# Four graph and attention layers on eight cores: the order of attention's transposes, mixings and scores on TensorE, and where the graph scores stand

**Profile.** How to read it: one execution, slowest core, us unless ns; L and a number is a source line. 1 busy time by engine, 2 the same in 40 slices (tenths; PEclk the granted TensorE clock), 3 DMA queues, 4 the chain that set the end, 5 groups by cost and what they waited for, 6 DMA issues and landing times.

```text
span 377.3 us, 9507 instructions; the slowest of 8 cores (376.1 to 377.3 us)
## 1 busy us (share of the span) xinstructions
PE 360.5 (96%) x3738; PEld 321.0 (85%) x3738; DVE 273.1 (72%) x693; ACT 178.3 (47%) x420; POOL 128.7 (34%) x154
## 2 busy tenths in 40 slices
PE   7999999999999999999799999999999998899996
PEld 7889898998998889898778878978977887789975
DVE  3964643527767868878758768659999898969493
ACT  2545735544664373563526346236353626161552
POOL 3121221044562634243512101105255366353740
PEclk9999999999999999999999999999999999999999
DMA  7997602200210200110200220200200000100002
GB/s 190 239 173 199 228 1 64 64 1 3 64 63 2 65 3 2 64 31 35 65 2 0 65 62 3 64 2 1 64 0 3 1 2 3 43 2 37 9 2 85
DMA packets 9404, 18.90 MB, mean 50 GB/s; under 512 B 1936, under 2 KB 6544, under 8 KB 9360
## 3 DMA queue, kind: packets, MB, share of 16 engines
q1 hardware_dynamic: 9072, 18.04, 16.8%
q10 hardware_dynamic: 288, 0.26, 0.3%
HBM read 16.72 MB, written 1.57 MB: 48 GB/s over the span
## 4 chain that ended last, share of the span: by engine, by line
PE 62%; DVE 15%; issue 7%; POOL 7%; ACT 5%; DMA 2%; SPq 1%; DVEq 0%; POOLq 0%; ACTq 0%
PE psum L667 22%; PE psum L664 18%; PE psum L685 3%; PE psum L627 3%; DVE s_sb L1453 3%; DVE v_x L1422 2%; PE psum L774 2%; PE psum L829 2%; PE psum L736 2%; DMA mask<-masks 2%; POOL y L486 2%; PE psum L699 2%; POOL y L484 2%; POOL s_sb L494 2%; ACT p_T L1111 1%
## 5 line engine op out<-in xcount | busy, mean ns | idle before, releaser
L667 PE MATMUL psum<-w_hi,h_hi 128*128 128x384 f32 x240 | 86.2, 360 | 2.3 <-DVE turned_or_lin L1541 1.2
L664 PE MATMUL psum<-h_hi,w_hi 128*128 128x256 f32 x288 | 84.0, 292 | 2.3 <-DVE x_all L1530 0.7
L664 PE MATMUL psum<-h_lo,w_hi 128*128 128x256 f32 x288 | 80.8, 283 | 0.0
L664 PE MATMUL psum<-h_hi,w_lo 128*128 128x256 f32 x288 | 80.7, 283 | 0.0
L667 PE MATMUL psum<-w_lo,h_hi 128*128 128x384 f32 x240 | 80.4, 336 | 0.0
L667 PE MATMUL psum<-w_hi,h_lo 128*128 128x384 f32 x240 | 80.2, 335 | 0.0
L664 PEld LDWEIGHTS psum<-h_hi,w_hi 128*128 128x128 f32 x288 | 54.9, 190 | 10.4 <-issue 7.0
L664 PEld LDWEIGHTS psum<-h_lo,w_hi 128*128 128x128 f32 x288 | 54.7, 191 | 0.1
L664 PEld LDWEIGHTS psum<-h_hi,w_lo 128*128 128x128 f32 x288 | 54.7, 191 | 0.1
L667 PEld LDWEIGHTS psum<-w_hi,h_hi 128*128 128x128 f32 x240 | 44.9, 188 | 10.4 <-issue 5.8
L667 PEld LDWEIGHTS psum<-w_hi,h_lo 128*128 128x128 f32 x240 | 45.1, 188 | 0.1
(11 more groups left out here) (141 smaller groups left out, 696.2 us busy)
## 6 DMA issues: line engine op xcount, KB each, us to landing
w_raw<-w_all SPq DMA_DIRECT2D x16, 576.0 KB, 3.8
rows_all<-v_all SPq DMA_DIRECT2D x15, 192.0 KB, 8.8
w_raw<-w_all SPq DMA_DIRECT2D x9, 192.0 KB, 7.6
out<-x_all SPq DMA_DIRECT2D x8, 192.0 KB, 1.9
x_all<-x_in SPq DMA_DIRECT2D x3, 384.0 KB, 10.3
adjq<-adjs SPq DMA_DIRECT2D x1, 256.0 KB, 6.3
adjt<-adjs SPq DMA_DIRECT2D x1, 256.0 KB, 8.0
adj_n<-adjs SPq DMA_DIRECT2D x1, 256.0 KB, 9.0
```

Source lines behind the costliest of these rows:

```text
L664: mm = nc.tensor.matmul(dst, w[:, s_, c, o * P:(o + 1) * P], h[:, c, 0:GT], start=(k == 0), stop=(k == 3 * C - 1))
L667: mm = nc.tensor.matmul(dst, h[:, c, row:row + P], w[:, s_, c], start=(k == 0), stop=(k == 3 * C - 1) and F.i < LAST)
```

**Timings so far.**

- time, three runs: 378.8, 379.52, 407.6 us, median 379.52
- profiled execution: its own time, span of the slowest core: 379.09 us, 377.3 us
- spans of the 8 cores: 376.1 to 377.3 us
- TensorE matmul busy: 360.5 us (96%)
- VectorE, ScalarE, GpSimd busy: 273.1, 178.3, 128.7 us
- TensorE busy in 120 to 190 us (att1), 190 to 261 us (first gcn and into the second): 66.41 of 70, 70.37 of 71 us
- TensorE and VectorE busy in 261 to 303 us (end of gcn): 40.24 and 38.44 of 42 us
- TensorE busy in 303 to 377 us (att3): 66.55 of 74 us
- starts of the two halves of graph mixing part 0, then of part 1: 206.58, 206.96, then 207.54 us
- starts of `a_score` of t = 0 in two successive att1 iterations: 140.39 and 156.30 us (chain and timeline)

**Task.**

```python
h = relu(layernorm(x))                       # x: 128 graphs x 64 nodes x 384
x = x + gnn(h, adj, L0...)                   # L0: 2 layers
h = relu(layernorm(x)); x = x + att1(h, adj) # L1: masked attention, 12 heads of 32
h = relu(layernorm(x)); x = x + gcn(h, adj)  # L2: 2 layers
h = relu(layernorm(x)); x = x + att3(h, adj) # L3: attention with an output product

# L0, each of 2 layers (temper = sqrt(384))
m_left, m_right = h @ W_left.T, h @ W_right.T
u = (h @ m_left.T / temper) * upper_and_diagonal(adj) + (h @ m_right.T / temper) * adj_tri.T
e = exp(u) * adj
ctx = (e / (sum(e) + 1e-10)) @ (h @ W_lin.T + b_lin)
h = relu((ctx - mean) / (std + 1e-3) * ln_a + ln_b)

# L1
q, k, v = h @ Wq + bq, h @ Wk + bk, h @ Wv + bv      # split in 12 heads
s = where(adj > 0, q @ k.T / sqrt(32) + beta * adj, -9e15)
out = softmax(s) @ v                                 # per head

# L2, each of 2 layers
a = softmax(h @ h.T / temper) * adj
attn = a / (sum(a) + 1e-10)
ctx = (attn * upper) @ (h @ Wl.T + bl) + diag(attn) * (h @ Ws.T + bs) + (attn * lower) @ (h @ Wr.T + br)
h = relu(layernorm(ctx) * g + beta)

# L3
a = softmax((q @ k.T) * 384**-0.5 + adj)             # q, k, v as in L1, 12 heads
out = (a @ v) @ Wo.T + bo
```

**Modification.** TensorE's order of work changes in every attention iteration. In att1 both turnings of p and the turning of h stand together after the six first projections, then come both value projections, then both mixings and both scores. In att3 the turnings stand closer together, both mixings and both scores follow each other, and both output products come last. For this, p turned of t = 1 is kept in the idle buffer `lin`, the values of odd groups in the idle `z_all` (set to zeros and ones once for each attention phase by GpSimd), the two mixings have banks 6 and 7, the scores of t = 0 and t = 1 lie side by side in banks 2 to 5, and h turned moves to banks 3, 4 and 7 while attention runs. `biased` of t = 0 now waits for the scores of both t, since they share banks. In gcn iterations `c_score` of F moves from behind the second projection to between the two parts of the mixing. The orders of VectorE, ScalarE and GpSimd follow. In att1, ScalarE's copies of the last two column projections (`a_keep(F, 4, 5)`) now come after both `a_keep_p` and after the copies of h turned. In gcn, VectorE's order changes too: the maximum of the scores comes first, and the statistics, additions to x and weight parts of some groups move. The number of matmuls, copies and bytes stays.

The core of the diff:

```diff
         pp = [psum[:, b, :] for b in (0, 1)]
-        s_bank, ob = psum[:, 2:6, 0:C * S], psum[:, 7, :]
-        h_bank = psum[:, 2:2 + C, 0:GT]
-        tp = (psum[:, 6, 0:4 * P], psum[:, 5, 0:2 * P])
-        TP_PAIRS = (range(0, 4), range(4, PAIRS))
+        TURNED_P = (((psum[:, 5, 0:2 * P], range(4, PAIRS)), (psum[:, 6, 0:4 * P], range(0, 4))),
+                    ((psum[:, 2, 0:4 * P], range(0, 4)), (psum[:, 5, 2 * P:4 * P], range(4, PAIRS))))
         SCORE = 5
...
+
+        def h_bank(F, c):
+
+            return psum[:, (3, 4, 7)[c] if (F + -1).att and (F + -1).i >= 0 else 2 + c, 0:GT]
+
+        def scores_of(t):
+
+            return psum[:, 2:6, t * C * S:(t + 1) * C * S]
+
+        def turned_p(t):
+
+            if t == 0:
+                return p_T[:]
+            return lin[:].rearrange("p t f -> p (t f)")[:, 0:PAIRS * P].rearrange("p (i q) -> p i q", q=P)
+
+        def values(g, t):
+
+            if g.par == 0:
+                return v_x[:, t]
+            own = z_all[:].rearrange("p g t f -> p (g t f)")[:, 0:T * 2 * PAIRS * (2 * HD + 2)]
+            return own.rearrange("p (t a i d) -> p t a i d", t=T, a=2, i=PAIRS)[:, t]
 
...
 
+            def set_values(n):
+
+                own = z_all[:].rearrange("p g t f -> p (g t f)")[:, 0:T * 2 * PAIRS * (2 * HD + 2)]
+                pool.wait_ge(*phase_end("h_turned", n))
+                nc.gpsimd.memset(own, 0.0).then_inc(z_cleared, 1)
+                pool.wait_ge(z_cleared, 1 if n == 2 else 2)
+                own = own.rearrange("p (m d) -> p m d", d=2 * HD + 2)
+                for e in (0, 1):
+                    nc.gpsimd.memset(own[e * S:(e + 1) * S, :, 2 * HD + e:2 * HD + e + 1], 1.0).then_inc(z_set, 1)
+                pool.wait_ge(z_set, 2 if n == 2 else 4)
+
...
                 a_add(g, 0)
+                a_add(g, 1)
                 a_shift(F, 0)
-                a_add(g, 1)
                 a_shift(F, 1)
...
 
+            def h_kept(X):
+
+                if X.exists:
+                    pe.wait_ge(*step("h_low" if X.att else "h_high", X, C - 1))
+
...
                     if F.lead:
-                        for name in ("scores_sided", "exps", "attended_kept"):
+                        for name in ("scores_sided", "exps", "graph_exps", "attended_kept"):
                             pe.wait_ge(*phase_end(name, F.n))
...
                         pe.wait_ge(*step("probs_kept", F + -1, 2 * T - 1))
-                    X = F + 1
-                    if X.exists:
-                        pe.wait_ge(*step("h_low" if X.att else "h_high", X, C - 1))
-                pe.wait_ge(*step("biased", F, t - 1))
+                    h_kept(F + 1)
+                if F.i == LAST:
+                    pe.wait_ge(*step("biased", F, t - 1))
                 for c in range(C):
...
                             r = slice(j * HD, (j + 1) * HD)
-                            mm = nc.tensor.matmul(psum[a * S:(a + 1) * S, 2 + j, c * S:(c + 1) * S],
+                            mm = nc.tensor.matmul(scores_of(t)[a * S:(a + 1) * S, j, c * S:(c + 1) * S],
                                                   q_T[r, F.par, c, own], k_T[r, F.par, c, own],
...
                     pe.wait_ge(*phase_end("context_whole", g.n))
+                if t == 0:
+                    pe.wait_ge(*step("heads_low" if (g + -1).third else "heads_out", g + -1, 0))
                 pe.wait_ge(*step("biased", g, T - 1))
                 pe.wait_ge(*step("weighed" if g.third else "exps", g, t))
-                for k, pairs in enumerate(TP_PAIRS):
-                    pe.wait_ge(*step("probs_kept", g, 2 * t + k - 2))
+                for k, (dst, pairs) in enumerate(TURNED_P[t]):
+                    if t == 1 and k == 1:
+                        pe.wait_ge(*step("probs_kept", g, 0))
                     for i, w in enumerate(pairs):
-                        mm = nc.tensor.transpose(tp[k][:, i * P:(i + 1) * P],
+                        mm = nc.tensor.transpose(dst[:, i * P:(i + 1) * P],
                                                  probs(g, t)[:, 2 * w:2 * w + 2].rearrange("p h k -> p (h k)"), ident)
...
             def att1(g, F, X):
-                for j in range(4):
+                for j in range(2 * C):
                     project(F, j)
                 a_turn_p(g, 0)
-                for j in range(4, 2 * C):
-                    project(F, j)
-                a_mix(g, 0)
                 a_turn_p(g, 1)
...
                 project(F, 2 * C)
+                project(F, 2 * C + 1)
+                a_mix(g, 0)
                 a_mix(g, 1)
                 a_score(F, 0)
-                project(F, 2 * C + 1)
                 a_score(F, 1)
...
                 turn_all(F)
+                project(F, 2 * C + 1)
+                a_turn_p(g, 1)
                 a_mix(g, 0)
-                a_turn_p(g, 1)
-                project(F, 2 * C + 1)
+                a_score(F, 0)
+                a_score(F, 1)
                 a_mix(g, 1)
-                a_score(F, 0)
                 a_out(g, 0)
-                a_score(F, 1)
                 a_out(g, 1)
...
                     return
-                for j in range(5):
+                for j in range(2 * C):
                     project(F, j)
                 a_turn_p(g, 0)
-                project(F, 5)
-                a_mix(g, 0)
+                project(F, 2 * C)
                 a_turn_p(g, 1)
                 turn_all(F)
-                project(F, 2 * C)
+                project(F, 2 * C + 1)
+                a_mix(g, 0)
                 a_mix(g, 1)
                 a_score(F, 0)
-                project(F, 2 * C + 1)
+                a_score(F, 1)
                 a_out(g, 0)
-                a_score(F, 1)
                 a_out(g, 1)
...
                 c_mix(g, 0)
+                c_score(F)
                 c_mix(g, 1)
...
                 project(F, 1)
-                c_score(F)
                 project(F, 2)
...
                 a_score(F, 0)
+                a_score(F, 1)
                 project(F, 2 * C + 1)
-                a_score(F, 1)
 
...
                 project(F, 2)
-                pe.wait_ge(*step("exps", F, T - 1))
+                pe.wait_ge(*step("graph_exps", F, T - 1))
+                project(F, 3)
                 a_turn_p(g, 0)
-                project(F, 3)
-                a_mix(g, 0)
                 a_turn_p(g, 1)
...
                 project(F, 4)
+                a_mix(g, 0)
                 a_mix(g, 1)
...
                 a_keep(F, 0, 1)
+                a_keep(F, 2, 3)
                 a_exps(g, 1)
-                a_keep(F, 2, 3)
+                normed(X, 0, 1)
                 a_keep_p(g, 0)
-                normed(X, 0, 1)
-                a_keep(F, 4, 5)
                 a_keep_p(g, 1)
                 turned(F)
+                a_keep(F, 4, 5)
                 split_w_hi(g.i)
...
                 a_keep(F, 2, 3)
+                a_keep(F, 4, 5)
                 a_keep_p(g, 0)
                 normed(X, 0, 1)
-                a_keep(F, 4, 5)
-                a_keep_o(g, 0)
                 a_keep_p(g, 1)
                 turned(F)
+                a_keep_o(g, 0)
                 a_keep_o(g, 1)
...
                     dve.wait_ge(v_set, 2)
+                if F.p == 1 and t == 0:
+                    dve.wait_ge(z_set, 4 if F.third else 2)
                 dve.wait_ge(*step("projected", F, 2 * C + t))
-                dve.wait_ge(*step("mixed", F + -1, t))
+                dve.wait_ge(*step("mixed", F + -2, t))
                 src = bank_of(F, 2 * C + t)
...
                         ins = nc.vector.tensor_tensor(
-                            v_x[e * S:(e + 1) * S, t, a, :, e * HD:(e + 1) * HD],
+                            values(F, t)[e * S:(e + 1) * S, a, :, e * HD:(e + 1) * HD],
                             src[own, f].rearrange("p (i d) -> p i d", d=HD),
...
                 bias = adj_n[:, F.p, t] if F.third else biasc[:, F.par, t]
-                dve.wait_ge(*step("scores", F, t))
+                dve.wait_ge(*step("scores", F, t if F.i == LAST else T - 1))
                 if not F.third:
...
                     ins = nc.vector.scalar_tensor_tensor(
-                        out=s_sb[:, b, c * HC:(c + 1) * HC], in0=s_bank[:, :, c * S:(c + 1) * S],
+                        out=s_sb[:, b, c * HC:(c + 1) * HC], in0=scores_of(t)[:, :, c * S:(c + 1) * S],
                         scalar=SCALE3 if F.third else SCALE1,
...
                 split_w_lo(g.i - 1)
-                a_keep_o(g, 0)
                 split_h(F, 0, 1, 2)
                 a_nat(F, 0)
+                a_nat(F, 1)
+                a_keep_o(g, 0)
+                a_keep_o(g, 1)
                 a_biased(F, 0)
                 a_top(F, 0)
+                a_biased(F, 1)
+                if X.att:
+                    a_top(F, 1)
+
+            def first_att3(g, F, X):
+                shift_of(X)
+                a_sums(g, 1)
+                a_nat(F, 0)
+                split_h(F, 0, 1, 2)
                 a_nat(F, 1)
```

(133 more changed lines are left out.)

27 lines of the change are left out of this document (14 added, 13 removed).

**Estimate beforehand.** TensorE was taken to bound the kernel nearly everywhere; graph layers 5.3, att3 2.7, att1 nothing and phase borders 0.5 us summed to 8.5 us off some 379.3 us, giving 371.5 us, 8 times in 10 between 366 and 377.5 us.

**After the run.** The kernel now needs 2.2% more time.

The changed kernel took 387.25 us (median of 386.81 to 387.57) where the kernel before took 379.31 us: ratio 1.0218, 95% interval 1.0204 to 1.0233. It is 8 us slower; 371.5 us was forecast. The spans of the changed kernel's cores lie between 382.6 and 385.8 us.

What follows compares the result with a forecast made beforehand.

Steps and rivals of the forecast that it cites:

- the borders of phases: Where phases of the kernel meet: the change was to give a gain of about 0.5 us.
- The graph term: Graph layers: scores inside the mixing save one fp32 stretch and cover a wait, 0.35 us in each of fifteen iterations, 5.3 us.
- 0.65 us won and 0.7 us lost: att1: two fewer fp32 stretches (0.4 us) and no waits for p copies (0.25 us), against a new 0.7 us wait.
- The forecast wait on the bank of the third column projection: att1, second value projection: ScalarE frees its bank at about 11.2 us, TensorE wants it at 10.5 us; 0.7 us wait.
- a gain of 2.7 us: att3: four fp32 stretches become three and exponentials get more time, 0.45 us in each of six iterations.
- The other side: Attention: t = 1 exponentials and ScalarE's chain delay turned h and scores, 1 to 1.5 us per iteration; 388 us; slower by over 2%: 0.04.

**Why the prediction was wrong.**

The forecast was 371.5 us, 8 us faster; the kernel took 387.25 us, 8 us slower than before.

**The main cause.** Four new waits of TensorE, of 2.33, 2.14, 1.89 and 2.48 us, and the half clock that followed them, which cost 5.2 us on the slowest core. TensorE's new order alone does not make them: with three edits to the orders of VectorE and GpSimd, and TensorE's order left as changed, two of the waits shrank to 0.6 and 1.6 us, the other two to 0.3 us or less, the clock stayed full, and the kernel took 376.25 us, 11.0 us less than the changed kernel and 0.7% less than the kernel before (ratio 0.9928, 0.9911 to 0.9945). Alone, moving GpSimd's filling of the second value buffer gave 4.6 us, VectorE's order at the start of gcn 2.5 us, and making the shift of the row statistics ahead of the value copy 2.2 us. They add to 9.3 of the 11.0 us. The size forecast does not come even so: 376.25 us is only 2.9 us under the kernel before, where 8 us were forecast.

**The step that failed: the borders of phases.** The prediction gave them a gain of 0.5 us and looked for costs in the steady iterations. The losses stand at the borders: 4.4 us where the first graph mixing starts and 5.4 us in the first two att3 iterations, both above what the steady iterations win. A first iteration has a new order of work on one engine and, on the others, the order of a special case. There VectorE still took the mixing early while TensorE now made it late, GpSimd's filling, 1.8 us done twice, stood once in the middle of the chain from row statistics to normalized x and once in front of VectorE's values and split of h, and VectorE made the shift of the statistics only after it had waited for the values. The prediction did not price the filling at all.

**The clock was not in the sum.** The trace before had full clock in every slice, and the prediction kept it. In the changed kernel every core shows, ahead of its last microseconds, 2 to 4 stretches at a granted clock of 0.50 (1.2 GHz), of 3.4 us and once of 6.8 us, each behind one of the long waits. All cores have the four waits at the same length, but not the same falls (4 of 8 cores after the wait in att1, 7 at the start of gcn, 4 and 7 in att3), so the cores of this one run price a fall: on the slowest core, against cores without it, the four cost 1.15, 1.55, 1.05 and 1.5 us, 5.2 us together. With idle transposes in two of the waits the clock stayed at 1.00 behind those on every core and fell on some behind the other two, and the kernel took 385.33 us, 1.9 us less. In the kernel before, whose longest wait in the attention stages was 0.7 us, it did not fall, and in the one with three edits, whose longest was 1.63 us, neither. The Trainium skill ("TensorE: Matmul & The Clock Gate", "What's actually happening") says that a monitor in the hardware sets the clock by how busy TensorE has been, and names a level of 1.2 GHz for an idle engine and one of 2.4 GHz for a busy one; the 0.50 and 1.00 of the windows agree.

**The graph term was about three times too large.** The prediction took 0.35 us for each of 15 iterations, 5.3 us. The size for one was right: steady ones went from 13.65 to 13.27 us. The count was not: a core has 4 groups, not 8, so there are 7 such iterations, and the five steady ones won 1.8 us together. With the graph scores moved alone, and VectorE's order as before, 0.8 us came of it: in iterations with row statistics TensorE waited longer for VectorE's copies of projections.

**att1 and att3 were counted with the same error.** For att1 the prediction had 0.65 us won and 0.7 us lost in each of seven iterations, nothing in sum. There are three. The forecast wait on the bank of the third column projection appeared once, 0.93 us. A wait that it did not name appeared in two iterations, 0.9 and 1.0 us: the exponential of t = 0 comes late, and ScalarE copies the first column projections behind it. The bias of t = 0 needs both scores now, but the trace shows VectorE busy with the outputs of both mixings up to that bias, with no idle time ahead of it; which of the two would hold it alone stays open. In the kernel with three edits the four intervals from the turning of h ahead of att1 to that at its end took 68.64 us against 67.97 before, a loss of 0.7 us. For att3 a gain of 2.7 us was forecast; in that kernel its three stretches take 77.9 us against 79.6, so 1.8 us. Only the first two of its four iterations have the new grouping; the last two keep the old one.

**The other side was named with the right time and the wrong reason.** The prediction gave 388 us for the case that the exponentials come late in 14 attention iterations. A late exponential cost a wait of 1 us or so in each of two iterations, and that of t = 0, not of t = 1; the 387 us came from four places that it did not look at. A right number on that side was chance.

**What to carry to other kernels.**

When an engine's order is regrouped, write the new order of each other engine beside it for the first and last iteration of every stage, not only for the steady one, and ask of each instruction that waits what stands behind it in its queue. One-time work such as clearing a buffer belongs where its engine is idle and no chain runs beside it: 1.8 us of it in each of two places cost 4.6 us here, because it stood in front of chains that TensorE waited for. A small VectorE instruction in such a chain is also priced by what GpSimd does at that moment (0.95 us and not 0.16 us for the shift). In a kernel that TensorE bounds, a wait of 2 us is priced with the slow clock that can follow it, up to 1.5 us here, and counts of iterations are taken from the code before they are multiplied.

**What the runs showed of the hardware.**

A VectorE instruction on 2 elements for each partition (the variance for the root, `ve`) took 1.70 or 1.71 us on all eight cores when GpSimd's clearing of 1584 elements ran beside it. On the slowest core it started at 131.63 us, while GpSimd's subtraction ran until 131.94 us, and the clearing, 1.43 us from 131.88 us, came next; instruction and clearing ended within 0.03 us. With the clearing moved away the same instruction took 0.34 us and ended within 0.02 us of GpSimd's subtraction (1.48 us from 131.78 us); where GpSimd stood still it took 0.17 us. The shift of the statistics did the same beside an addition, 0.95 us and not 0.16 us. The Trainium skill ("SBUF — State Buffer", "Who interferes with whom") says that VectorE and GpSimd share one pair of ports under an exclusive lock and that a `tensor_scalar` instruction, which this one is, can take it; the trace agrees in that the ends coincide, but no run here tells the lock from another reason.

TensorE at half clock did not always cost half its speed. A stretch of 3.4 us at 0.50 costs at most 1.7 us, if TensorE does half the work in it. In the changed kernel it cost 1.55 us at the first graph mixing (19.06 us on a core that had it, 17.50 us on the one that had not), 1.5 us behind the second att3 wait (41.0 and 39.5 us), 1.15 us in att1 (17.36 and 16.22 us), and nothing in the first att3 iteration, which took 25.27 us with 3.4 us at half clock, 25.27 us with none and 26.32 us with 6.8 us. What took up the rest of the delay is not shown.

Transposes whose result nobody read kept the granted clock at 1.00 through two waits of over 2 us, on all eight cores.
